# Feed-forward with tokens as rows, each 128 tokens routed alone, first batch attended tile by tile, no rotation tables, weights split where they land

## The diff under test

1. Feed-forward: the adapter vectors are computed with the token tile as the stationary operand and 512 columns of weights moving, so tokens are rows. ScalarE squares them; GpSimd folds 16 squares into a norm by four additions for each of the four quarters; each tile is routed by itself; VectorE masks and sums the vectors in free dimensions, and a matmul with the identity turns the sum around.
2. Queries and keys are rotated with the plain cosines and sines, broadcast over heads, in fused operations; the four product tables and the code that filled them are gone.
3. Batch 0: each tile of 128 tokens is normed, rotated, transposed, split and stacked alone, its scores start when its own stacks are there, and part of its feed-forward moves into the step of its attention. A step `1FANX` does the rest.
4. Each piece of the weights lands in a buffer of its own, and its low part is written over it; nearly all of those subtractions are GpSimd's.
5. The shift by the maxima, scores and maxima are ordered by tile; unit order and PSUM banks are given for each kind of step.

```diff
-    for v in range(4):
-        u += [("A", "scores", 4 * v + k) for k in range(4)] + [("F", "vecs", v)]
...
+        u = (a("scores", *range(4)) + f("vecs", 0) + a("scores", *range(4, 10)) + f("vecs", 1) + a("maxT", 0)
+             + a("scores", *range(10, 14)) + f("vecs", 2) + a("scores", 14, 15) + f("vecs", 3) + a("maxT", 1))
+    u += (a("st", *range(4)) + f("maskT", 0) + a("st", *range(4, 8)) + f("spread", 0, 1) + a("st", *range(8, 12))
+          + f("maskT", 1) + a("pv", 0, 1) + f("spread", 2, 3))
...
+            at = (nc.sbuf_base + 31) // 32 * 32
+            w_in[k] = sb(f"w_{k}_in", s)
+            w_lo[k] = nc.alloc_sbuf_tensor_at(f"w_{k}_lo", [P, *s], F32R, offset=at)
...
-        q_cos = sb("q_cos", [TILES, DIM])
-        q_sin = sb("q_sin", [TILES, DIM])
-        k_cos = sb("k_cos", [TILES, CTX])
-        k_sin = sb("k_sin", [TILES, CTX])
...
# TensorE
-                        cols = slice((2 * v + k) * P, (2 * v + k + 1) * P)
-                        terms = [(w[:, c, cols], y[:, c, :]) for w, y in
-                                 ((w_hi["a"], yT_hi), (w_lo["a"], yT_hi), (w_hi["a"], yT_lo)) for c in range(CHUNKS)]
+                    t, h = v // 2, v % 2
+                    cols = slice(h * DIM, (h + 1) * DIM)
+                    terms = [(yT[:, c, tile(t)], w[:, c, cols]) for yT, w in
+                             ((yT_hi, w_hi["a"]), (yT_hi, w_lo["a"]), (yT_lo, w_hi["a"])) for c in range(CHUNKS)]
...
-                            ins = nc.tensor.matmul(ps[q * HD:(q + 1) * HD, 0:SEQ],
-                                                   pick[:, parity * HD:(parity + 1) * HD],
-                                                   squares[:, 2 * q + parity, :], start=(parity == 0),
-                                                   stop=(parity == 1), skip_group_check=True)
...
-                    nc.tensor.matmul(ps[:, 0:SEQ], spread_sum, ssqT[:, :], start=True, stop=True
+                    nc.tensor.matmul(ps[:, 0:P], v_wide[:, t, :], ident, start=True, stop=True).then_inc(S["vsum_done"], 1)
...
# VectorE
-                    dve.tensor_scalar(normed, x_next[:, t, :], aggr[:, t, 0:1], rms[:, 0, t:t + 1],
-                                      ALU.subtract, ALU.mult).then_inc(S["q_step"], 1)
+                        did("q_step", dve.scalar_tensor_tensor(out=normed, in0=x_next[:, t, :], scalar=aggr[:, t, 0:1],
+                                                               in1=qw_b[:, :], op0=ALU.subtract, op1=ALU.mult))
...
-                    dve.tensor_tensor(out, heads(normed), heads(q_cos[:, t, :]), ALU.mult).then_inc(S["q_step"], 1)
+                        did("q_step", dve.scalar_tensor_tensor(out=each, in0=each, scalar=scale, in1=turn,
+                                                               op0=ALU.mult, op1=ALU.mult))
...
-                    dve.tensor_tensor(part, part, spread[:, 2 * v:2 * v + 2, :], ALU.mult).then_inc(S["picked"], 1)
+                    both = vecs[:, 2 * t:2 * t + 2, :].rearrange("p h (q a r) -> p (h q) a r", q=2, r=RANK)
+                    did("sum_step", dve.tensor_tensor(both, both, picks, ALU.mult))
+                    did("sum_step", dve.tensor_tensor(vecs[:, 2 * t, :], vecs[:, 2 * t, :], vecs[:, 2 * t + 1, :],
+                                                      ALU.add))
+                    did("sum_step", dve.tensor_tensor(vecs[:, 2 * t, 0:SEQ], vecs[:, 2 * t, 0:SEQ],
+                                                      vecs[:, 2 * t, SEQ:2 * SEQ], ALU.add))
+                    did("sum_step", dve.tensor_reduce(v_sum[:, :], vecs[:, 2 * t, 0:SEQ].rearrange(
+                        "p (a r) -> p r a", r=RANK), AX.X, ALU.add))
...
# GpSimd
+                def norm(b, v):
+
+                    t, h = v // 2, v % 2
+                    sq = squares[:, v, :].rearrange("p (a r) -> p a r", r=RANK)
+                    pool.wait_ge(S["squared"], due("squared", b, v + 1))
+                    for k, wide in enumerate((8, 4, 2)):
+                        pool.tensor_tensor(sq[:, :, 0:wide], sq[:, :, 0:wide], sq[:, :, wide:2 * wide], ALU.add
+                                           ).then_inc(S["folded"], 1)
+                        pool.wait_ge(S["folded"], due("folded", b, 3 * v + k + 1))
+                    pool.tensor_tensor(norms[:, t, h * 32:(h + 1) * 32], sq[:, :, 0], sq[:, :, 1], ALU.add
+                                       ).then_inc(S["normed_ready"], 1)
...
# VectorE, order of a step of the loop
+                maxima_of(range(0, 4))
+                if N:
+                    rotate_queries(n, 0, 0)
+                maxima_of(range(4, 10))
+                if N:
+                    rotate_queries(n, 0, 1)
+                maxima_of(range(10, 14))
+                route(0)
+                maxima_of(range(14, 16))
...
# VectorE, batch 0
-                    statistics(n)
-                    tables(dve, "q_tables", HEADS, qw_b, q_cos, q_sin)
-                    dve.wait_ge(S["q_tables"], 4 * TILES)
...
+                    rotate_queries(n, 0, 0)
+                    rotate_queries(n, 0, 1)
+                    dve.wait_ge(S["q_roped"], due("q_roped", n, 1))
+                    rotate_keys(n, (0,))
...
+                    rotate_queries(n, 1, 0)
+                    low_queries(0)
+                    low_keys(0)
...
-LO_BY_POOL, LO_BY_DVE, X_OUT_LAST = (0, 1, 4, 9, 10, 11, 8), (2, 3, 5, 6, 7), 8
+LO_BY_POOL, LO_BY_DVE = (0, 1, 2, 3, 4, 6, 7, 8, 9, 10, 11), (5,)
```

More of the change, by code:

```diff
@@ L173, in build @@
[L173 to L180, removed]
+        expand_f = spread[:, :, :].rearrange("p j t -> p (j t)").bitcast(F32)
@@ new lines, in step @@
+                    sp.wait_ge(S["k_roped"], due("k_roped", 0))
+                    load_x(1)
+                    return
+                if here == "ANX":
+                    shift(0, 0)
+                    shift(0, 1)
+                    for c in range(6, len(W_PIECES)):
+                        load_weights(sp, c)
+                elif "A" in here:
+                    sp.wait_ge(S["pv_done"], due("pv_done", i - 1))
+                    load_values(i)
+                    shift(i, 0)
+                    sp.wait_ge(S["biased"], due("biased", i - 1))
+                    sp.wait_ge(S["y_ready"], due("y_ready", i - 1))
+                    load_res(i)
+                    shift(i, 1)
@@ new lines, in adapter_vecs, with maxima_transposed @@
+                    products(ps[:, :], terms[:2 * CHUNKS], last=False)
+                    if h == 0:
+                        pe.wait_ge(S["yT_lo_ready"], due("yT_lo_ready", b, t + 1))
+                    products(ps[:, :], terms[2 * CHUNKS:], first=False).then_inc(S["vecs_done"], 1)
+                def maxima_transposed(t):
+                    pe.wait_ge(S["maxed"], due("maxed", i, HEADS * (t + 1)))
+                    ps = take("maxT", t)
+                    nc.tensor.transpose(ps[0:HD, 0:P], maxima[:, t, :], ident).then_inc(S["maxT_done"], 1)
@@ L494, in base @@
+                def base(b, t, start, end):
+                    if start == 0 and (not isinstance(b, int) or b > 0):
+                        pe.wait_ge(S["out_ready"], due("out_ready", b - 1, t + 1))
+                    terms = [(yT[:, c, tile(t)], w[:, c, :]) for yT, w in
                              ((yT_hi, w_hi["w"]), (yT_lo, w_hi["w"]), (yT_hi, w_lo["w"])) for c in range(CHUNKS)]
-                    products(acc[t][:, :], terms[start:end], None, first=(start == 0), last=False)
+                    products(acc[t][:, :], terms[start:end], first=(start == 0), last=False)
@@ L591, in both_y_transposed, with delta_high @@
-                def both_y_transposed():
-                    y_transposed(0)
-                    y_transposed(1)
+                    products(ps[:, :], terms[:2 * CHUNKS], last=False)
+                    pe.wait_ge(S["o_lo_ready"], due("o_lo_ready", i, t + 1))
+                    products(ps[:, :], terms[2 * CHUNKS:], first=False).then_inc(S["proj_done"], 1)
+                def delta_high(t):
+                    pe.wait_ge(S["u_hi_ready"], due("u_hi_ready", f, t + 1))
+                    products(acc[t][:, :], [(u_hi[:, j, tile(t)], w[:, j, :]) for w in (w_hi["b"], w_lo["b"])
+                                            for j in range(ROUTES)], first=False, last=False)
@@ L595, in step, with delta_low @@
+                def delta_low(t):
+                    pe.wait_ge(S["u_lo_ready"], due("u_lo_ready", f, t + 1))
+                    products(acc[t][:, :], [(u_lo[:, j, tile(t)], w_hi["b"][:, j, :]) for j in range(ROUTES)],
+                             first=False).then_inc(S["acc_done"], 1)
+                F, A, N = "F" in here, "A" in here, "N" in here
                 if here == "NX":
-                    pe.wait_ge(S["const_loaded"], 16)
+                    pe.wait_ge(S["ident_loaded"], 16)
@@ L610, in step @@
-                if F:
-                    squared_norms()
-                    base(0, 4, 12 if A else 6)
-                    norms_transposed()
```

(229 more changed lines are left out.)

1227 lines of the change are left out of this document (548 added, 679 removed).

## The program it belongs to

```python
x = x + tanh(g_xattn) * attention(layernorm(x), ctx, ctx)    # q and k RMS-normed, rotated, 16 heads, 4 KV heads, causal, @ w_out.T
x = x + tanh(g_ffn) * ffn(layernorm(x))

def ffn(x):                                       # 64 adapters of rank 16, the best 4 of each token
    vecs = einsum('arh,bsh->bsar', A, x)
    _, idx = top_k(norm(vecs, axis=-1), 4)
    routes = one_hot(idx, 64).sum(-2) / 4
    v = einsum('bsa,bsar->bsr', routes, vecs)
    delta = einsum('bsa,ajr,bsr->bsj', routes, B, v)
    return einsum('bsh,jh->bsj', x, W) + bias + delta
```

## Baseline

| What | Value |
|---|---|
| device time, median of 3 runs | 493.42 us |
| device time of the profiled execution | 493.81 us |
| span of the profiled execution | 492.1 us |
| PE busy | 431.2 us (88%), 2678 matmuls |
| VectorE (DVE) busy | 389.6 us (79%), 1129 instructions |
| ScalarE (ACT) busy | 153.0 us (31%) |
| GpSimd (POOL) busy | 119.1 us (24%) |
| HBM read, written | 18.25 MB, 4.19 MB |

### One profiled run, no edit

The page is one execution under the profiler, slowest core; times in us unless marked ns, Lnnn a source line. Parts: engine busy times, 40 slices in busy tenths (PEclk is TensorE's granted clock), DMA queues, the critical chain, the costliest instruction groups (busy, mean ns, idle before and its releaser), DMA issues. The chain is left out here.

```text
span 492.1 us, 8506 instructions
## 1 busy us (share of the span) xinstructions
PE 431.2 (88%) x2678; PEld 333.8 (68%) x2678; DVE 389.6 (79%) x1129; ACT 153.0 (31%) x295; POOL 119.1 (24%) x128
## 2 busy tenths in 40 slices
PE   0256769999899989999899989998999989899997
PEld 0143238857796579758886679757984889567875
DVE  6979988879896989789996989698987964595062
ACT  0443421371027301460137102640137013610320
POOL 4475652050113112130305012220205020500100
PEclk9999897999999999999999999999999999999999
DMA  6775253012511152104311252105300341000001
GB/s 220 295 175 217 88 131 97 3 55 59 147 52 55 24 130 101 55 0 107 106 44 53 56 129 71 55 3 134 120 3 1 85 131 44 2 2 30 14 1 43
DMA packets 23445, 38.59 MB, mean 78 GB/s; under 512 B 4672, under 2 KB 11968, under 8 KB 23424
## 3 DMA queue, kind: packets, MB, share of 16 engines
q1 hardware_dynamic: 21888, 33.74, 24.7%
q10 hardware_dynamic: 1152, 4.19, 2.2%
q0 software_dynamic: 384, 0.39, 0.4%
HBM read 18.25 MB, written 4.19 MB: 46 GB/s over the span
## 5 line engine op out<-in xcount | busy, mean ns | idle before, releaser
L1113 POOL TENSOR_SCALAR_AFFINE_SELECT probs<-probs 128x512 f32<-128x512 f32 x64 | 53.2, 862 | 129.0 <-ACT probs L689 128.9
L861 DVE CUSTOM_DVE_ANT_0 probs<-bank,const 128x128 f32<-128x128 f32 (+1 forms) x256 | 74.5, 352 | 9.9 <-PE bank L442 8.4
L689 ACT ACTIVATE probs<-bank 128x512 f32<-128x512 f32 x96 | 50.9, 676 | 25.1 <-PE bank L503 25.1
L713 ACT ACTIVATE probs<-bank 128x512 f32<-128x512 f32 x32 | 19.1, 597 | 119.0 <-PE bank L416 119.0
L442 PE MATMUL bank<-k_stack,q_stack 96*128 96x256 f32 x256 | 40.7, 307 | 7.6 <-PEq L438 6.6
L442 PEld LDWEIGHTS bank<-k_stack,q_stack 96*128 96x128 f32 x256 | 37.1, 209 | 9.6 <-PEq L438 7.6
L416 PE MATMUL bank<-yT_hi,w_a_hi 128*128 128x256 f32 x256 | 42.1, 287 | 0.5 <-DVE maxima L861 0.2
L416 PE MATMUL bank<-yT_hi,w_a_lo 128*128 128x256 f32 x256 | 41.5, 285 | 0.0
L416 PE MATMUL bank<-yT_lo,w_a_hi 128*128 128x256 f32 x256 | 41.2, 283 | 0.0
L1122 POOL TENSOR_TENSOR r_rms<-r_rms,minus_half 128x1 f32<-128x1 f32 x16 | 8.8, 548 | 125.2 <-DVE r_rms L972 125.2
L779 ACT CAST yT_hi<-bank 128x512 fp32r<-128x512 f32 x16 | 9.4, 586 | 93.9 <-PE bank L427 93.9
(11 more groups left out here) (129 smaller groups left out, 829.6 us busy)
## 6 DMA issues: line engine op xcount, KB each, us to landing
q_stack<-vecs SPq DMA_DIRECT2D x96, 128.0 KB, 2.3
x_next<-in_x SPq DMA_DIRECT2D x8, 512.0 KB, 3.6
x_res<-in_x SPq DMA_DIRECT2D x8, 512.0 KB, 3.4
out<-x_out SPq DMA_DIRECT2D x16, 256.0 KB, 2.0
k_stack<-roped SPq DMA_DIRECT2D x84, 32.0 KB, 1.9
probs<-in_weights ACTq DMA_DIRECT2D x3, 512.0 KB, 8.6
ctx_next<-in_ctx SPq DMA_DIRECT2D x8, 128.0 KB, 3.3
in_yT<-in_weights ACTq DMA_DIRECT2D x2, 512.0 KB, 6.9
```

The lines of the kernel that those rows point to most:

```text
L689: nc.scalar.activation(to, bank("st", u)[:, :], ACT.Exp).then_inc(S["exp_done"], 1)
L713: nc.scalar.activation(squares[:, 2 * v:2 * v + 2, :], ps, ACT.Square).then_inc(S["squared"], 1)
L861: dve.tensor_tensor_reduce(slot, ps[:, k * SEQ:k * SEQ + keys], mask[:, 2 * P - keys:2 * P], 1.0, LOWEST, ALU.add, ALU.max, maxima[:, t * ...
L1113: pool.affine_select(out=block_, in_=block_, compare_op=ALU.is_ge, fill=0.0, base=0, pattern=[[0, GROUP], [1, P]], channel_multiplier=-1). ...
```

## A guess before measuring

TensorE was taken to set the loop's pace, with VectorE close behind and sharing it after the change. From 493.4 us, 14 (loop), 8 (start) and 2 (last feed-forward) came off: 469.4, forecast as 470 us, range 454 to 489.

## Timing with the edit

New time over old: 1.1336, so slower.

The changed kernel takes 559.53 us, the median of 4 runs (556.66 to 562.88), against 493.59 us for the kernel before, measured beside it. The ratio is 1.1336, with a 95% interval from 1.1272 to 1.1401. The change makes the kernel 65.9 us slower; 470 us were forecast.

What follows compares the result with a forecast made beforehand.

Steps and rivals of the forecast that it cites:

- TensorE gets 3.1 us a batch less: In the loop: cheaper adapter products and dropped sums of squares, less 0.6 us for the mask's spread, relieve TensorE by 3.1 us.
- The 2.6 us a batch: Adapter products on TensorE: 768 matmuls of 256 columns, 124 us, become 384 of 512, 103 us, saving 2.6 us a batch.
- VectorE gets 1.5 to 2 us a batch more and shares the pace: In the loop: fused rotations and tiles routed alone add 1.5 to 2 us, so VectorE ends near 49 us a batch.
- GpSimd's additions may hold VectorE up: In the loop: 16 new additions a batch may delay VectorE, so only 2 of 3.1 us a batch count, 14 us in all.
- The prediction's rival: In the loop: every GpSimd addition stalls a VectorE operation fully, VectorE passes 55 us a batch; about 498 us; slower had 0.11.
- The start gives 8 us: At the start: no tables filled, scores begin after half of batch 0, feed-forward work fills TensorE's idle time; 8 us gained.
- The last feed-forward gives 2 us: At the end: the last feed-forward overlaps its routing better, gaining 2 us.
- The strongest way to the other side: Full-length stalls by GpSimd's additions make VectorE the bound; the loop loses more than the start gains; about 498 us; slower had 0.11.

## Afterwards

### Why the prediction was wrong

Forecast were 470 us and a range from 454 to 489; 559.5 us were measured. The change costs 65.9 us, and undoing parts of it (the first two rows below) or leaving work out (the last two) gives 60.7 us back:

| What is taken away, each on top of the one before | time, us | gain |
|---|---|---|
| nothing: the changed kernel | 559.5 | |
| next batch's load issued before the 24 stacking transfers | 547.2 | 12.4 |
| its statistics before the low parts of y on VectorE | 530.6 | 16.6 |
| three of four additions of a norm on GpSimd (left out) | 516.2 | 14.4 |
| eight subtractions of weights on GpSimd (left out) | 498.9 | 17.3 |

**The main cause of the outcome** is twofold, in nearly equal parts. One part is the order at the turn of a step, 28.9 us: the load queued behind the stacking, and the statistics behind VectorE's wait for the transposed y. In batch 0's step VectorE idled 16.5 us for the load. In the loop it came late to the maxima, TensorE idled for them (4.7 us at one turn, of which 2.4 us fall to VectorE's idle time at the loop's jump), and its clock fell. The other part is GpSimd's new work, 31.7 us, mostly because VectorE's instructions get longer while GpSimd runs. Waits have a smaller share: 4.3 us of the 14.4 are gained behind the last transpose of maxima, where VectorE waits for the norms, and TensorE waited 4.8 us for the masks behind the subtractions. With both GpSimd loads left out VectorE's busy time fell by 31.4 us (425.2 to 393.8 us) at an unchanged 1173 instructions, nearly what the time fell by. The 31.7 us are what leaving the work out is worth, not what the change's own share of it cost: the kernel before had low parts to make too, five of the eight on GpSimd, and an addition of the bias that lengthened VectorE's instructions as well. What follows is told in the order of the prediction.

**TensorE gets 3.1 us a batch less: wrong, and the first step that failed.** The adapter products were priced by dividing a group's busy time by its count: 0.161 us for 256 columns against 0.268 us for 512, which made the wider form cheaper. But the intervals of neighbouring groups overlap, so a group's busy time holds part of its neighbours'. Starts do not overlap. TensorE's timeline of the kernel before, four matmuls of 256 columns a line:

```profile
294.11 0.64 PE L416 MATMUL bank<-yT_hi,w_a_hi 128*128 128x256 f32 x4
294.58 0.63 PE L416 MATMUL bank<-yT_hi,w_a_lo 128*128 128x256 f32 x4
295.06 0.64 PE L416 MATMUL bank<-yT_lo,w_a_hi 128*128 128x256 f32 x4
```

And of the kernel after, four of 512 columns a line:

```profile
282.40 1.09 PE L399 MATMUL bank<-w_a_hi,yT_hi 128*128 128x512 f32 x4
283.33 1.10 PE L399 MATMUL bank<-w_a_lo,yT_hi 128*128 128x512 f32 x4
284.26 1.10 PE L399 MATMUL bank<-w_a_hi,yT_lo 128*128 128x512 f32 x4
```

From line to line it is 0.47 us for four narrow ones, so 0.118 us each, and 0.93 us for four wide ones, 0.233 us each. A batch's 96 narrow or 48 wide ones both take about 11.3 us. The 2.6 us a batch did not exist. With all four causes of the table taken away, TensorE's busy time of a step at full clock, from 153.43 to 206.55 us, is 50.9 us, against 51.6 before (255.82 to 309.58 us): the whole change is worth 0.6 us a batch there. The Trainium skill has a related warning, in "Perfetto Trace Analysis", section "Identifying the Most-Contended Engine": matmul busy time is not a good measure of how close a kernel is to its limit, since matmuls are pipelined. It does not speak of the price of one matmul. This trace agrees that busy time misleads: the same matmul comes to 0.161 us by it and to 0.118 us by starts.

**VectorE gets 1.5 to 2 us a batch more and shares the pace: mis-sized.** A step of the loop has 51.7 us of VectorE's busy time after (243.87 to 308.40 us) and had 46.9 before, 4.8 us more. An estimate splits them: count as stretched every VectorE instruction that ran over 40 ns longer than the quickest tenth of its line and shape. The stretching is then 4.3 us in this step and was 2.1 before, and VectorE's own work is 47.4 us and was 44.8. So the own work grew by 2.6 us where 1.5 to 2 were forecast, and the stretching by 2.2 where none was counted for VectorE. With GpSimd's additions mostly left out VectorE is busy for 50.1 us in such a step.

**GpSimd's additions may hold VectorE up: right in kind, not counted in the sum.** The prediction saw a 422 ns rotation take 2510 ns and used it only to trim the gain. It also looked only at the additions. GpSimd makes eleven of twelve low parts of weights after the change and made seven before, and they stand nowhere in the sum; leaving eight of them out was worth 17.3 us, the additions 14.4. VectorE's and GpSimd's timelines of the kernel after show one pair:

```profile
63.42 2.34 POOL L251 TENSOR_TENSOR w_w_lo<-w_w_in,w_w_hi 128x1024 fp32r<-128x1024 f32 x1
...
63.49 2.55 DVE L1049 TENSOR_SCALAR roped<-x_res,r_aggr,r_rms 128x512 f32<-128x512 f32 x1 [0.66 <-POOL r_rms L1206]
```

The instruction takes 0.55 us where GpSimd is idle. Here it takes 2.55 us and ends just behind the subtraction that began before it. The Trainium skill, "SBUF — State Buffer", section "SBUF: two separate sides", says that VectorE and GpSimd share a port pair as an exclusive lock for a whole instruction. This pair agrees.

The same estimate for the whole kernel puts each stretched instruction down to the GpSimd operation that it overlapped longest. VectorE's stretching in us:

| beside GpSimd's | before | after | three of four additions left out | all four causes taken away |
|---|---|---|---|---|
| new additions | | 4.6 | 0.2 | 0.0 |
| addition of the bias | 11.4 | 9.3 | 2.0 | 0 |
| subtractions of weights | 7.8 | 16.0 | 16.0 | 0 |
| causal masks | 3.0 | 15.9 | 15.2 | 13.7 |
| other (tables) | 0.8 | | | |
| sum | 23.0 | 45.9 | 33.3 | 13.8 |

In the changed kernel no instruction is stretched in this sense without GpSimd beside it. The prediction's rival, that every addition stalls a VectorE operation for its length, is not what this estimate shows: the new additions keep GpSimd busy for about 60 us and stretch VectorE by 4.6. Leaving three of four out takes 4.4 us of stretching away beside them and 7.3 beside the older addition of the bias, which then runs earlier. The kernel before had 11.4 us of that, so these 7.3 us are a gain of leaving work out and not a cost that the change brought. The masks stretch VectorE by 12.9 us more than before, though GpSimd has the same 64 of them; they now fall beside other work of VectorE's, and no run changed that.

**The start gives 8 us: wrong.** Batch 0's maxima are through after 38.1 us, against 40.2 before, a gain of 2.1 us. The first step after them is 23.6 us longer. Leaving out the subtractions gives 9.3 us of that back (68.1 to 58.8 us), the load ahead of the stacking another 9.3 (77.9 to 68.6). The prediction has no term for the order of the transfers and of VectorE's work at the turn of a step: it put at nothing what measured 28.9 us.

**The last feed-forward gives 2 us: right.** From the last transpose of maxima to the end it takes 72.9 us, against 75.5. It could have been more: with three of the four additions left out it takes 66.6 us, because VectorE waits there for the norms.

**The strongest way to the other side, 498 us: the right engine, but too small.** It made VectorE the bound by stalls of the additions. It had neither the subtractions nor the late load, and it left out that TensorE's pauses lower its own clock. The windows view of one step of the kernel after, and below it one of the kernel with all four causes taken away:

```profile
243.87:308.40 64.53, 56.20 (x279) 40.88 (x278) 51.67 (x146) 17.46 (x39) 17.59 (x29) 0.89 0.23 61
```

```profile
153.43:206.55 53.12, 50.93 (x280) 37.73 (x278) 47.41 (x144) 17.46 (x39) 13.04 (x17) 1.00 0.28 73
```

The same matmuls take 56.20 us at a mean granted clock of 0.89 and 50.93 us at 1.00. So about 5 of the 11.4 us between these steps are busy time at the lower of the clock's two levels, 1.2 instead of 2.4 GHz, and in the longer step TensorE had idled 4.7 us for VectorE. The longer step has the loop's jump in it and the shorter one has not, so the difference is not all due to the four causes. The clock was not held up by itself in any run, so its share is not shown apart from the pauses'.

**What stays open.** With all four causes taken away the kernel is still 4.9 us slower than the kernel measured beside it before the change (498.9 against 494.0 us), although it leaves work out. Its first step takes 58.8 us against 54.3. Two more, 3 to 4 and 4 to 5, take 59.5 and 58.9 us where their neighbours take 53.1 and 53.4, with a granted clock of 0.94 against 1.00. These two hold the jump back of the loop, and 2 us of idle time on VectorE just behind the second jump. The kernel before jumps too, but VectorE goes from its last result to the first maximum without a pause, and all steps take about 53.8 us:

```profile
293.34 0.75 DVE L981 SCALAR_TENSOR_TENSOR x_out<-acc,gates,x_out 128x512 f32<-128x512 f32 x1
294.01 0.28 DVE L861 CUSTOM_DVE_ANT_0 probs<-bank,const 128x128 f32<-128x128 f32 x1
```

Why VectorE stands still at the jump only after the change was not tried, nor what the masks' stretching of VectorE is worth in time. How much of the 28.9 us is the pauses and how much the clock is open as well. An estimate of what the clock took is the busy time of TensorE, which fell by 13.1 us (455.5 to 442.4 us) for the same 2224 matmuls when the load and the statistics were put first.

### What to carry to other kernels

Price a matmul by the distance of starts in the timeline, never by a group's busy time over its count: here the latter showed a gain of 2.6 us a batch that did not exist. When a diff reorders a queue, write down for every load what stands in front of it and who waits for it: here putting one load first gave 12.4 us back. Work moved to GpSimd is not free for a busy VectorE. See in the timeline which VectorE instructions will stand beside it, and beside GpSimd's older work once that is pushed back; here leaving out a part of the new work gave 31.7 us back.

### What the runs showed of the hardware

A VectorE copy of 4 columns, 170 ns by itself, took 2093 ns beside GpSimd's subtraction of 2.83 us, 1375 ns beside its addition of the bias of 2.38 us and 565 ns beside a causal mask of 0.64 us. The maxima, which read PSUM, were not lengthened: 286 and 419 ns on average after, 285 and 418 ns before, for 128 and 256 columns. A pause of 4.7 us on TensorE was followed by groups of four 512-column matmuls of 1.8 to 2.1 us instead of 1.1, until about 10 us after it. In the kernel with the load and the statistics first, pauses of 0.55, 0.18, 0.88 and 1.26 us at the same place were still followed by groups of 1.9 to 2.1 us, with a mean clock of 0.91 from 228 to 288 us.
